# Fewer and reordered semaphore waits, and activation-table loads requested ahead of them, in an eight-core macaron block

**Profile.** One profiled execution on the slowest core, in us unless ns is written; L12 is line 12 of the kernel. 1 busy time (PEld: TensorE's weight loads), 2 busy tenths in 40 slices (PEclk: granted clock), 3 DMA queues, 4 the chain that ended last, 5 costly groups with the idle time before them and its releaser, 6 DMA issues.

```text
span 380.1 us, 10665 instructions; the slowest of 8 cores (376.8 to 380.1 us)
## 1 busy us (share of the span) xinstructions
PE 343.0 (90%) x3544; PEld 279.6 (74%) x3544; DVE 317.7 (84%) x1059; ACT 268.3 (71%) x553; POOL 264.6 (70%) x414
## 2 busy tenths in 40 slices
PE   0798999999999989997878687999999999999996
PEld 0477778788888878785656466788888788888974
DVE  3979799868889967987779999999987899986554
ACT  3477486778867686776769895687857996794651
POOL 4689999947967955845246866888776798886320
PEclk9969999999999999998988989999999999999999
DMA  6943100002101110000010210200010121110001
GB/s 169 312 143 70 44 3 2 16 4 55 30 3 31 31 30 17 14 2 3 1 28 2 58 30 3 60 16 0 17 32 0 31 58 30 34 26 3 16 1 41
DMA packets 8869, 13.89 MB, mean 37 GB/s; under 512 B 1264, under 2 KB 3952, under 8 KB 8816
## 3 DMA queue, kind: packets, MB, share of 16 engines
q1 hardware_dynamic: 8816, 13.21, 13.8%
HBM read 5.23 MB, written 0.52 MB: 15 GB/s over the span
## 4 chain that ended last, share of the span: by engine, by line
PE 65%; POOL 12%; DVE 8%; issue 7%; ACT 5%; DMA 1%; SPq 0%; DVEq 0%; ACTq 0%; POOLq 0%
PE banks L517 17%; PE banks L602 11%; PE banks L582 7%; PE banks L566 7%; PE banks L543 6%; PE banks L617 5%; PE banks L493 4%; PE banks L495 4%; PE banks L494 4%; POOL rot L868 3%; POOL S L894 2%; DMA small<-in_small 1%; POOL rot L887 1%; POOL hT_lo L861 1%; PE banks L544 1%
## 5 line engine op out<-in xcount | busy, mean ns | idle before, releaser
L868 POOL TENSOR_TENSOR rot<-rot,rsin 128x512 f32<-128x512 f32 x64 | 82.2, 1289 | 6.9 <-DVE rsin L967 6.8
L985 DVE CUSTOM_DVE_ANT_0 S<-banks,cst,rn 128x128 f32<-128x128 f32 x256 | 72.7, 346 | 13.4 <-PE banks L544 12.8
L894 POOL TENSOR_TENSOR S<-S,mn 128x512 f32<-128x512 f32 x64 | 66.6, 1046 | 16.4 <-DVE mn L985 16.1
L680 ACT ACT_TABLE_LOAD x36 | 46.2, 1283 | 11.4 <-PE banks L517 4.3
L493 PE MATMUL banks<-wqkv_hi,hT 128*128 128x512 f32 x96 | 46.1, 480 | 5.2 <-POOL hT_lo L861 3.7
L695 ACT ACTIVATE sq<-banks 128x512 f32<-128x512 f32 x64 | 36.3, 597 | 19.1 <-PE banks L495 13.4
L967 DVE TENSOR_TENSOR rot<-banks,rope 128x512 f32<-128x512 f32 x64 | 43.7, 683 | 6.4 <-ACT sq L695 6.0
L731 ACT ACTIVATE PT<-banks 128x512 f32<-128x512 f32 x64 | 37.3, 597 | 15.5 <-PE banks L517 15.2
L602 PE MATMUL banks<-mT,w 128*128 128x256 f32 (+1 forms) x192 | 46.2, 392 | 0.7 <-ACT mT L674 0.7
L967 DVE TENSOR_TENSOR rsin<-banks,rope 128x512 f32<-128x512 f32 x64 | 43.5, 680 | 0.0
L517 PE MATMUL banks<-cst,S 128*128 128x128 f32 x256 | 38.3, 276 | 5.1 <-POOL S L894 1.6
(11 more groups left out here) (127 smaller groups left out, 812.6 us busy)
## 6 DMA issues: line engine op xcount, KB each, us to landing
Va<-Vb SPq DMA_DIRECT2D x56, 130.0 KB, 2.3
w_in<-in_wqkv SPq DMA_DIRECT2D x3, 256.0 KB, 5.5
w_in<-in_wqkv SPq DMA_DIRECT2D x1, 768.0 KB, 9.4
w<-in_w SPq DMA_DIRECT2D x2, 341.0 KB, 7.4
xs<-in_x SPq DMA_DIRECT2D x4, 128.0 KB, 7.2
wo<-in_wo SPq DMA_DIRECT2D x1, 512.0 KB, 6.1
rope<-in_consts SPq DMA_DIRECT2D x1, 512.0 KB, 9.5
out<-xs SPq DMA_DIRECT2D x4, 128.0 KB, 1.8
```

Source lines behind the costliest of these rows:

```text
L680: act.preload_act_table_set(name)
L868: pool.tensor_tensor(c4[:, heads], c4[:, heads], s4[:, heads, 1::-1, :], ALU.add).then_inc(po_add, 1)
L894: pool.tensor_tensor(s4, s4, least, ALU.subtract).then_inc(po_S, 1)
L985: m = dve.tensor_tensor_reduce(S[:, u.par, half, h % 4, :], banks[bank_of("scores", u.n, e)][:, P * j:P * (j + 1)], mask, rn[:, u.n % 4, h ...
```

**Starting point.**

| | value |
|---|---|
| median of 3 runs | 382.61 us (381.47 to 410.42) |
| profiled execution | 382.41 us, span of its slowest core 380.1 us |
| PE busy | 343.0 us (90%) |
| DVE busy | 317.7 us (84%) |
| ACT busy | 268.3 us (71%), 36 table loads among it |
| POOL busy | 264.6 us (70%) |

**Reference program.**

```python
def _layer(x, wqkv, qs, ksc, wo, lg, lb, w1, b1, w2, b2):
    h = shift_token(x)                      # half of the columns one token later
    q, k, v = split(h @ wqkv, 3)            # 8 heads of 64
    q = l2norm(q) * qs; k = l2norm(k) * ksc
    q, k = rotary_xpos(q, k)
    x = x + local_attention(q, k, v) @ wo   # windows of 64, each sees itself and the one before
    h = layernorm(shift_token(x)) * lg + lb
    a, g = split(h @ w1 + b1, 2)            # 341 columns each
    return x + (a * gelu(g)) @ w2 + b2

def _L0_attn_ref(x, ig_w, ig_b, ag_w, ag_b, a_param):
    gate_x = sigmoid(block_diag_linear(x, ig_w, ig_b))
    gate_a = sigmoid(block_diag_linear(x, ag_w, ag_b))
    log_a = -8.0 * gate_a * softplus(a_param)
    a, a2 = exp(log_a), exp(2.0 * log_a)
    normed_x = x * gate_x * sqrt(clip(1.0 - a2, 1e-07))
    p = cumprod(a); p_prefix = clip(shifted(p), 1e-07)
    return p_prefix * cumsum(normed_x / p_prefix)

x = x + 0.5 * ffn(layernorm(x))             # ffn: _layer twice
x = x + _L0_attn_ref(layernorm(x), ...)
x = x + 0.5 * ffn(layernorm(x))
```

**Change tried.** Three things. `Once` stands between each engine's stages and its `wait_ge`: a wait whose value that engine has already waited for on that semaphore (or a higher one) is not emitted. `tables(...)` moves ahead of the waits in the eight stages that call it behind waits. Where a stage has several waits, their order changes, so that the wait whose producer is placed last in the program comes first. No arithmetic and no order of stages changes. The rest of the diff puts `_once` into every other wait in the same way.

```diff
+class Once:
+    def __init__(self, engine):
+        self.engine, self.passed = engine, {}
+
+    def wait_ge(self, semaphore, value):
+        if value > self.passed.get(semaphore.name, 0):
+            self.passed[semaphore.name] = value
+            self.engine.wait_ge(semaphore, value)
...
             def qk(u):
-                pe.wait_ge(po_lo, u.m + 1)
+                pe_once.wait_ge(po_lo, u.m + 1)
                 for n in range(2):
                     bank = bank_of("qk", u.n, n)
-                    pe.wait_ge(set_lo_next if u.layer else set_lo, 1 if u.layer else n + 1)
-                    pe.wait_ge(*free(bank))
+                    pe_once.wait_ge(set_lo_next if u.layer else set_lo, 1 if u.layer else n + 1)
+                    pe_once.wait_ge(*free(bank))
...
             def scores(u):
-                pe.wait_ge(ac_qT, u.n + 1)
-                pe.wait_ge(ac_kT, u.n + 1)
+                pe_once.wait_ge(ac_kT, u.n + 1)
+                pe_once.wait_ge(ac_qT, u.n + 1)
...
             def squares(u):
-                act.wait_ge(dv_sq, u.n)
                 for n in range(2):
-                    act.wait_ge(pe_qk, 2 * u.n + 1 + n)
+                    act_once.wait_ge(pe_qk, 2 * u.n + 1 + n)
+                    act_once.wait_ge(dv_sq, u.n)
...
             def norms(u):
-                act.wait_ge(po_cl, u.n + 1)
                 tables(LOG_EXP)
+                act_once.wait_ge(po_cl, u.n + 1)
...
             def exps(u, half):
-                act.wait_ge(pe_PT, 2 * u.n + 1 + half)
-                act.wait_ge(pe_O, due(2 * (u.n - 2) + 1 + half))
                 tables(LOG_EXP)
+                act_once.wait_ge(pe_PT, 2 * u.n + 1 + half)
+                act_once.wait_ge(pe_O, due(2 * (u.n - 2) + 1 + half))
...
             def multiplier(p):
-                act.wait_ge(dv_m, p.ended + 1)
                 tables(SQRT)
+                act_once.wait_ge(dv_m, p.ended + 1)
...
             def rope_of(u, n):
-                dve.wait_ge((pe_qT, pe_kT)[n], due(u.n - 1))
+                dve_once.wait_ge(ac_sq, 2 * u.n + 1 + n)
+                dve_once.wait_ge((pe_qT, pe_kT)[n], due(u.n - 1))
                 if n == 0:
-                    dve.wait_ge(set_rope_next if u.layer else set_rope_2 if u.tile else set_rope, 1)
-                dve.wait_ge(ac_sq, 2 * u.n + 1 + n)
+                    dve_once.wait_ge(set_rope_next if u.layer else set_rope_2 if u.tile else set_rope, 1)
...
             def square_sums(u):
-                dve.wait_ge(po_rn, due(u.n - 1))
-                dve.wait_ge(ac_sq, 2 * u.n + 2)
+                dve_once.wait_ge(ac_sq, 2 * u.n + 2)
+                dve_once.wait_ge(po_rn, due(u.n - 1))
```

More of the change, by code:

```diff
@@ L483, in _ @@
         def _(pe):
+            pe_once = Once(pe)
             read = {}
@@ L507, in values @@
                 bank = bank_of("values", u.n)
-                pe.wait_ge(po_lo, u.m + 1)
-                pe.wait_ge(set_lo_next if u.layer else set_lo_v, 1)
-                pe.wait_ge(*free(bank))
+                pe_once.wait_ge(po_lo, u.m + 1)
+                pe_once.wait_ge(set_lo_next if u.layer else set_lo_v, 1)
+                pe_once.wait_ge(*free(bank))
                 times_wqkv(banks[bank], u, 2).then_inc(pe_v, 1)
@@ L521, in turn_q @@
             def turn_q(u):
-                pe.wait_ge(po_add, 2 * u.n + 1)
+                pe_once.wait_ge(po_add, 2 * u.n + 1)
                 turn(bank_of("turn_q", u.n), [rot[:, u.par, P * c:P * (c + 1)] for c in range(4)], pe_qT, (ac_qT, u.n + 1))
             def turn_k(u):
-                pe.wait_ge(po_k, u.n + 1)
+                pe_once.wait_ge(po_k, u.n + 1)
                 turn(bank_of("turn_k", u.n), [rot[:, u.par, P * c:P * (c + 1)] for c in range(4, 8)], pe_kT, (ac_kT, u.n + 1))
             def scores(u):
-                pe.wait_ge(ac_qT, u.n + 1)
-                pe.wait_ge(ac_kT, u.n + 1)
+                pe_once.wait_ge(ac_kT, u.n + 1)
+                pe_once.wait_ge(ac_qT, u.n + 1)
                 two = [bank_of("scores", u.n, e) for e in range(2)]
                 for bank in two:
-                    pe.wait_ge(*free(bank))
+                    pe_once.wait_ge(*free(bank))
                 r = u.tile
@@ L549, in probs_T @@
             def probs_T(u, half):
-                pe.wait_ge(po_S, 2 * u.n + 1 + half)
+                pe_once.wait_ge(po_S, 2 * u.n + 1 + half)
                 turn(bank_of(f"probs_{half}", u.n), [S[:, u.par, half, j, :] for j in range(4)], pe_PT,
@@ L555, in times_v @@
                 bank = bank_of("times_v", u.n, half)
-                pe.wait_ge(ac_P, 2 * u.n + 1 + half)
+                pe_once.wait_ge(ac_P, 2 * u.n + 1 + half)
                 if half == 0:
                     passes = u.n // PASS + 1
-                    pe.wait_ge(moved[u.seq][u.tile], moves_done(u.tile, passes))
+                    pe_once.wait_ge(moved[u.seq][u.tile], moves_done(u.tile, passes))
                     if u.tile > 0:
-                        pe.wait_ge(moved[u.seq][u.tile - 1], moves_done(u.tile - 1, passes))
-                pe.wait_ge(*free(bank))
+                        pe_once.wait_ge(moved[u.seq][u.tile - 1], moves_done(u.tile - 1, passes))
+                pe_once.wait_ge(*free(bank))
                 for h in range(4):
@@ L577, in out_proj @@
                 bank = bank_of("out_proj", p.m)
-                pe.wait_ge(ac_OT, SEQS * (p.m + 1))
-                pe.wait_ge(load_2, LOADS_2)
-                pe.wait_ge(*free(bank))
+                pe_once.wait_ge(ac_OT, SEQS * (p.m + 1))
+                pe_once.wait_ge(load_2, LOADS_2)
+                pe_once.wait_ge(*free(bank))
                 for c in range(4):
@@ L587, in mid @@
             def mid(p):
-                pe.wait_ge(dv_r1, p.m + 1)
+                pe_once.wait_ge(dv_r1, p.m + 1)
                 turn(bank_of("mid", p.m), [Ym[:, s, p.cols] for s in range(SEQS)], pe_mid, (ac_nb, p.m + 1))
             def norm_T(p):
-                pe.wait_ge(ac_nb, p.m + 1)
+                pe_once.wait_ge(ac_nb, p.m + 1)
                 turn(bank_of("norm_T", p.m), [nb[:, s, :] for s in range(SEQS)], pe_nT, (ac_mT, p.m + 1))
             def hidden(p):
-                pe.wait_ge(ac_mT, p.m + 1)
-                pe.wait_ge(set_w1, 1)
+                pe_once.wait_ge(ac_mT, p.m + 1)
+                pe_once.wait_ge(set_w1, 1)
                 for c, (first, rows) in enumerate(CHUNKS):
                     bank = bank_of("hidden", p.m, c)
-                    pe.wait_ge(*free(bank))
+                    pe_once.wait_ge(*free(bank))
                     for n in (1, 0):
@@ L612, in down @@
                 bank = bank_of("down", p.m)
-                pe.wait_ge(*free(bank))
                 for c in range(NCH):
                     rows = rows_down(c)
-                    pe.wait_ge(dv_gg, NCH * p.m + c + 1)
+                    pe_once.wait_ge(dv_gg, NCH * p.m + c + 1)
+                    if c == 0:
+                        pe_once.wait_ge(*free(bank))
                     m = pe.matmul(banks[bank][:, 0:WIDE], w2[0:rows, p.layer, c, :], gT[0:rows, p.par, c, :],
@@ L622, in turn_x @@
             def turn_x(p):
-                pe.wait_ge(dv_R, p.ended + 1)
+                pe_once.wait_ge(dv_R, p.ended + 1)
                 turn(bank_of("turn_x", p.ended), [after[:, p.par, s, :] for s in range(SEQS)], pe_x, (dv_y, p.m + 1))
@@ L627, in bias_of_w1 @@
                 bank = bank_of("bias_of_w1", p.m)
-                pe.wait_ge(load_2, LOADS_2)
-                pe.wait_ge(load_c, LOADS_C)
-                pe.wait_ge(*free(bank))
+                pe_once.wait_ge(load_2, LOADS_2)
+                pe_once.wait_ge(load_c, LOADS_C)
+                pe_once.wait_ge(*free(bank))
                 for l in range(LAYERS):
@@ L641, in x_T @@
             def x_T(p):
-                pe.wait_ge(dv_xn, p.ended + 1)
+                pe_once.wait_ge(dv_xn, p.ended + 1)
                 turn(bank_of("x_T", p.ended), [xn[:, s, :] for s in range(SEQS)], pe_xT, (ac_xT, p.ended + 1))
@@ L646, in gates @@
                 bank = bank_of("gates", p.ended)
-                pe.wait_ge(ac_xT, p.ended + 1)
-                pe.wait_ge(*free(bank))
+                pe_once.wait_ge(ac_xT, p.ended + 1)
+                pe_once.wait_ge(*free(bank))
                 for n in (1, 0):
@@ L654, in back @@
             def back(p):
-                pe.wait_ge(dv_h, p.ended + 1)
+                pe_once.wait_ge(dv_h, p.ended + 1)
                 turn(bank_of("back", p.ended), [R_h[:, s, :] for s in range(SEQS)], pe_back, (dv_x2, p.ended + 1))
             def y0_T(p):
-                pe.wait_ge(load_c, LOADS_C)
-                pe.wait_ge(dv_yn, p.begun + 1)
+                pe_once.wait_ge(load_c, LOADS_C)
+                pe_once.wait_ge(dv_yn, p.begun + 1)
                 turn(bank_of("y0_T", p.begun), [yn[:, s, :] for s in range(SEQS)], pe_y0, (ac_y0, p.begun + 1))
@@ L672, in _ @@
         def _(act):
+            act_once = Once(act)
```

(134 more changed lines are left out.)

114 lines of the change are left out of this document (57 added, 57 removed).

**Effect.** Change in run time: -2.5%.

The changed kernel took 372.19 us (median of 4 runs, 371.33 to 372.80), against 382.04 us for the kernel before in the same session: 9.85 us less, ratio 0.975 with a 95% interval of 0.9731 to 0.977. One of the four executions of the kernel before was a slow one, 410.42 us; the median of its other three is 381.47 us, 9.3 us above the changed kernel, and ratios are of fast executions alone. The gain is over 2% and about twice the forecast one (377.5 us).

The account below looks back on a forecast made before the run. TensorE was taken to bound the kernel, though not alone (65% of the chain), with only time between instructions able to shrink. The sum was 382.6 - 5 - 1 + 1 = 377.6 us; predicted 377.5 us, range 370 to 384 us.

Parts of the forecast that it names:

- the table requests: ScalarE's table loads: requested first, they fill idle time before the loads; given 1 us of the end.
- the 8.5 us of idle time: ScalarE idle before table loads, 11.4 us less 2.9 at the start; given 1 us, as ScalarE has 5% of the chain.
- the chain's 7% of issue: Time between instructions on the chain, 26.6 us; a fifth of it, about 5 us, was to go with the removed waits.
- a third to a half of the waits would go: Written waits in all stages: this share repeats what the engine has seen and goes, mostly from stages never on the chain.
- named only as a danger: Strongest slower case: removed waits were passed while engines were busy, leftover ones cost about 0.1 us at some hundred handoffs; 391 us.
- the new order of the waits: Few waits left per stage: with the last producer's wait first, the others are passed only after it; charged 1 us.

**Why the prediction was right in direction and wrong in its causes.**

**The main cause.** The prediction gave the table requests 1 us. With them alone moved ahead of the waits the kernel took 374.90 us against 381.90, 7.0 of the 9.85 us; with everything else of the change and the requests left behind the waits it took 379.82 us. Requesting ScalarE's activation tables ahead of the waits is the main cause of the measured outcome. A request behind a wait puts a load of 1283 ns between the arrival of the input and the instruction that uses it; ahead of the wait it runs while ScalarE waits. ScalarE's idle time ahead of loads fell by 7.9 us, from 11.4 to 3.5. No load can win more than its own 1.28 us, and two of them had more idle time than that (1.36 and 2.25 us). Counted that way, the nine loads after the start of the kernel that have more than 0.1 us of idle time sum to 6.9 us (1.28 + 1.28 + 0.81 + 0.58 + 0.58 + 1.21 + 0.71 + 0.13 + 0.34), an estimate from the kernel before that comes close to the measured 7.0.

**The step that failed: how much of ScalarE counts.** The prediction scaled the 8.5 us of idle time down to 1 us because ScalarE had only 5% of the chain that ended last. That share says how much of the path is booked to ScalarE, and not how much of this idle time lies on it. Where ScalarE sat idle before a load, its input came last, and whoever needs the result waits for the load too. That nearly all of this idle time counts for the end is what the 7.0 us of the run with the requests alone show. The chain of the kernel before does contain these loads, but largely under another name (start us, us, what):

```profile
210.16 0.50 POOL ss L872
210.65 0.01 issue
210.66 0.04 ACT L680
210.70 1.26 issue
211.96 0.22 ACT lns L701
```

The timeline of the same core has in that place

```profile
210.66 1.28 ACT L680 ACT_TABLE_LOAD   x1 [0.58 <-POOL ss L872]
```

so the 1.26 us of "issue" are the table load. When the chain's pieces are laid over all 36 loads of that core, 8.1 of its 28.1 us of "issue" lie inside loads, 7.3 of them just ahead of a piece of ScalarE's, and 2.8 us more are booked to the load itself: 10.1 us of loads on the path. In the changed kernel the same sum is 1.1 + 5.3 = 6.4 us, and with the requests alone moved 1.1 + 4.0 = 5.1 us. The chains are those of one core each and take different ways, so these sums say which kind of work stood on the path; the size of the gain is taken from the runs.

**The waits.** The prediction read the chain's 7% of issue as the price of written waits and gave their removal 5 us. With the repeated waits left out and nothing else changed the kernel took 380.24 us against 381.90, 1.7 us less for 747 semaphore instructions. That a third to a half of the waits would go was about right: 747 of 1458 semaphore instructions went. Their price was wrong. Part of the "issue" was table loads, as above. What it had named only as a danger, that many of the removed waits were passed while the engine was busy anyway, is what VectorE's records in the kernel before show. A semaphore instruction lasts 21 or 50 ns there, and 426 of the 443 on the slowest core are passed while VectorE computes, as on core 1 at 60.717 and 60.786 us, under a TENSOR_TENSOR that runs from 60.702 for 692 ns. The Trainium skill names such instructions (Perfetto Trace Analysis, section "Identifying Dependency Chains"): an instruction that waits on several engines may have EventSemaphore instructions with the further conditions put before it. The trace agrees: the kernel before has such instructions ahead of VectorE's row minimum, told below, among the 1458 semaphore instructions of a core.

**The order.** The prediction charged 1 us for the new order of the waits, on the belief that the wait written first is met first. The sign was wrong. The records show the reverse in this kernel: the wait written first is carried by the working instruction itself, and the later ones become semaphore instructions ahead of it. In VectorE's row minimum (`row_least`), written with the waits for the scores, the norms, the transposes and the mask in this order, the instruction carries the wait for the scores and the other three stand before it. In `square_sums` the reduction carries the wait for `po_rn` in the kernel before, which was written first, and the one for `ac_sq` in the changed kernel, where that comes first. So the change puts the latest producer where it holds up no other wait. With the order alone changed the kernel took 381.51 us against 381.90, a ratio of 0.998 [0.9963, 0.9996].

**The sum.** Forecast were 5 + 1 - 1 = 5 us, measured 1.7 + 7.0 + 0.4 = 9.1 us for the parts alone, and 9.85 us for the whole. The whole gives 0.2 to 0.75 us more than the parts together, by which median of the kernel before is taken (381.47 or 382.04 us); no run says where that comes from. The forecast time of 377.5 us was 5.3 us too high. The range of 370 to 384 us held the 372.19 us in part by luck: the waits were put 3.3 us too high and the tables 6.0 us too low, and part of one miss hid part of the other. The prediction gave most of its weight, 0.65, to a change of less than 2%, and the change was 2.5%.

**The clock.** TensorE's mean granted clock rose as well, from 0.968 to 0.984 on the cores of the kernel before to 0.986 to 0.991. Much of the rise lies where most of the lead arises: between 165 and 225 us of the kernel before the eight cores were granted 0.89 to 0.97, and between 165 and 217 us of the changed kernel 0.97 to 1.00, so TensorE fell less often to the lower of its two levels, 1.2 GHz. With the requests alone moved it was 0.94 to 1.00 there (165 to 222 us), with the exp's requests alone 0.88 to 0.91. What it is worth can be judged from cores of one kernel that differ in the clock:

```profile
core 1: 376.9 us, clock 0.984
...
core 6: 378.0 us, clock 0.968
```

That is 1.1 us for 0.016 of the clock, but single pairs scatter: core 2 needed 380.1 us at 0.973. Over 20 executions of the kernel before on record, the 32 core spans with a clock of 0.980 or more average 377.4 us and the 51 with less than 0.975 average 378.6 us. The rise of about 0.01 is then worth some 1 us by these rows, an estimate. With everything of the change but the moved requests the cores' clocks stayed at 0.966 to 0.985, so the rise came with the requests and is part of what they gave; no run separates it from the loads' own time.

**What to carry to other kernels.**

Where ScalarE changes tables behind a wait, put the request ahead of the wait: no cost of it showed here, and the idle time that the profile shows ahead of a table load is a candidate for the end, not to be scaled down by ScalarE's share of the chain. To size it, take each load's own idle time, at most the length of the load, and look at what waits behind it. Waits that an engine has already passed are worth leaving out, but price them by a run: here 747 semaphore instructions gave 1.7 us.

**What the runs showed of the hardware and of the profile.**

- Removing idle time ahead of the table loads moved the end nearly one to one: 6.9 us of idle time, each load counted with at most its own 1.28 us (7.9 us without that limit), and 7.0 us of the end.
- "Issue" in the chain is not only the cost of issuing: 8.1 of 28.1 us lay inside table loads, to be found by laying the timeline of ScalarE beside the chain.
- A semaphore instruction was recorded with 21 or 50 ns on VectorE, 17 or 38 ns on ScalarE and 51 ns in TensorE's queue, apart from a few that lasted longer; two of them in a row in TensorE's queue start 125 ns apart (median of 29 pairs on core 0 of the kernel before). Yet 336 fewer in that queue, with 411 fewer elsewhere, moved the end by only 1.7 us.
- Of several waits on one instruction, the one written first in this kernel stood on the instruction itself and was met last, as for the row minimum and the sums of squares on VectorE.
